# Closing step of an image: last sums ahead of the similarities, counts ahead of the maximum, centres multiplied by ScalarE

**Trace summary.** How to read it: one execution, slowest core, us unless ns; L and a number is a source line. 1 busy time by engine, 2 the same in 40 slices (tenths; PEclk the granted TensorE clock), 3 DMA queues, 4 the chain that set the end, 5 groups by cost and what they waited for, 6 DMA issues and landing times. The chain is left out here.

```text
span 3977.5 us, 94584 instructions
## 1 busy us (share of the span) xinstructions
PE 3816.2 (96%) x26630; PEld 3462.0 (87%) x26630; DVE 3620.8 (91%) x9274; ACT 3126.2 (79%) x8201; POOL 2329.1 (59%) x2602
## 2 busy tenths in 40 slices
PE   8899999999999999999999999999999999999977
PEld 8898898989989899898998989899898998989955
DVE  6899998989989899898998989999898998989976
ACT  4587887878878788787887878788787887878877
POOL 0465665656656565665656656566565665656576
PEclk9999999999999999999999999999999999999999
DMA  4566666766666666666666666666666666666655
GB/s 136 153 215 204 205 217 192 220 198 215 218 194 216 196 215 210 201 216 193 218 206 205 215 198 218 200 211 216 200 214 197 214 216 193 219 191 218 204 177 178
DMA packets 378263, 807.43 MB, mean 203 GB/s; under 512 B 49712, under 2 KB 50304, under 8 KB 378240
## 3 DMA queue, kind: packets, MB, share of 16 engines
q1 hardware_dynamic: 279168, 537.28, 43.9%
q0 software_dynamic: 99072, 269.88, 20.6%
HBM read 537.22 MB, written 269.75 MB: 203 GB/s over the span
## 5 line engine op out<-in xcount | busy, mean ns | idle before, releaser
L292 POOL DMA_INDIRECT blend<-centre_table,rows x2048 | 1977.3, 965 | 578.5 <-issue 562.4
L503 PE MATMUL sim_ps<-class_t,stage 128*128 128x80 f32 x7936 | 973.5, 277 | 4.4 <-DVE found L418 2.0
L503 PEld LDWEIGHTS sim_ps<-class_t,stage 128*128 128x128 f32 x7936 | 950.0, 196 | 9.4 <-DVE found L418 5.1
L333 ACT ACTIVATE square<-blend 128x256 bf16<-128x256 f32 x2048 | 830.2, 421 | 125.4 <-DVE blend L403 124.9
L430 DVE SCALAR_TENSOR_TENSOR blend<-blend,alpha,image 128x256 f32<-128x256 f32 x2048 | 851.1, 474 | 28.8 <-ACT alpha L338 28.8
L529 PE MATMUL conv_ps<-y_hi,w_hi 128*128 128x512 f32 x2048 | 859.9, 420 | 9.0 <-ACT y_hi L328 9.0
L320 ACT ACTIVATE result<-conv_ps,bias 128x512 f32<-128x512 f32 x1024 | 648.7, 684 | 233.9 <-PE conv_ps L534 233.8
L343 ACT ACTIVATE image<-xt_ps 128x1024 f32 (+1 forms) x495 | 509.0, 1028 | 397.5 <-PE xt_ps L515 396.3
L529 PE MATMUL conv_ps<-y_hi,w_lo 128*128 128x512 f32 x2048 | 810.9, 396 | 0.0
L403 DVE TENSOR_TENSOR blend<-blend,image 128x1024 f32<-128x1024 f32 x512 | 622.4, 1216 | 126.5 <-DMA blend<-centre_table,rows 126.5
L288 POOL COPY rows<-index 128x4 uint32 (+1 forms) x496 | 333.8, 673 | 620.4 <-PE yt_ps L494 619.8
(11 more groups left out here) (60 smaller groups left out, 3819.5 us busy)
## 6 DMA issues: line engine op xcount, KB each, us to landing
out_dram<-result SPq DMA_DIRECT2D x512, 512.0 KB
stage<-in_x_dram SPq DMA_DIRECT2D x496, 512.0 KB, 4.7
blend<-centre_table,rows POOLq DMA_INDIRECT x2048
blend<-in_x_dram SPq DMA_DIRECT2D x16, 512.0 KB, 3.7
centre_table<-centre POOLq DMA_DIRECT2D x16, 80.0 KB, 3.7
blend<-in_L_conv_fc_w_dram SPq DMA_DIRECT2D x1, 256.0 KB, 2.8
blend<-in_L_conv_centroids_dram SPq DMA_DIRECT2D x1, 80.0 KB, 1.9
bias<-in_L_conv_fc_b_dram SPq DMA_DIRECT2D x1, 1.0 KB, 2.7
```

Source lines behind the costliest of these rows:

```text
L292: pool.indirect_dma_start(blend[:, u, t, :], None, table, bass.IndirectOffsetOnAxis(rows[:, u, t:t + 1], 0)).then_inc(s_gather[u], 16)
L333: nc.scalar.activation(square[:, t], blend[:, (u + 2) % U, t], ACT.Square, accum_out=distance[:, u % 2, t:t + 1]).then_inc(s_dist, 1)
L503: last = nc.tensor.matmul(sim_ps[:, t, :], stage_of(b, u)[:, k, t * P:(t + 1) * P], class_t[:, k, :], start=(k == 0), stop=(k == KC - 1))
```

**Timings so far.**

| What | Value |
|---|---|
| time, median of 3 runs (lowest, highest) | 3976.71 us (3976.09, 3976.93) |
| the profiled execution's own time, its span | 3979.35 us, 3977.5 us |
| mean granted TensorE clock | 0.979 of full |
| busy share PE, DVE, ACT, POOL | 96%, 91%, 79%, 59% |
| idle of DVE ahead of the delta (L403), on gathers | 126.5 us |
| idle of POOL ahead of rows (L286), on the table's landing, 16 times | 51.0 us |
| centres (L443), 16 times, each | 0.48 us |
| count (L436), reciprocal (L438), each | 0.15 us, 0.16 us |
| squares (L333), 128 x 256, one with its accumulator read | about 0.4 us apart |

**Reference program.**

```python
sim = einsum('bchw,nc->bnhw', l2_normalize(features), l2_normalize(centroids))
idx = argmax(sim, axis=1)                       # a class for every pixel
mask = one_hot(idx, N, axis=1)
sum_x = einsum('bnhw,bchw->bnc', mask, features)
count = sum(mask, axis=(2, 3))[:, :, None]
cent = sum_x / maximum(count, 1.0)              # needs the whole image
delta = einsum('bnhw,bnc->bchw', mask, cent) - features
alpha = exp(-mean(square(delta), axis=1, keepdims=True))
x = features + alpha * delta
out = relu(einsum('bchw,oc->bohw', x, fc_w[:, :, 0, 0]) + fc_b[None, :, None, None])
```

**Patch.** In the closing step, TensorE issues the last sums of the image ahead of the similarities of the new block, not behind them. VectorE makes the count and the reciprocal ahead of the maximum, not behind the blend. The product of sums and reciprocal goes from VectorE to ScalarE, where it stands behind y_hi and ahead of the squares; its wait for the earlier table write goes with it. In the step that closes the first image TensorE keeps its order.

```diff
+        def closes(b, j, u):
+            return isinstance(j, int) and j == 0 and u == 0 and live(b, j, u, 1)
...
 # ScalarE, behind y_hi, ahead of the squares
+                if closes(b, j, u):
+                    act.wait_ge(s_cchain, b * 2)
+                    if behind(b, j, u, BLOCKS + 1):
+                        act.wait_ge(s_table, landed(b - 2))
+                    nc.scalar.activation(centre[:, :], sum_ps[:, 0:C], ACT.Copy, scale=count[:, 1:2]).then_inc(s_centre, 1)
...
 # VectorE, behind y_lo, ahead of the maximum
+                if closes(b, j, u):
+                    dve.wait_ge(s_sum, done(i - 1))
+                    nc.vector.tensor_scalar(count[:, 0:1], sum_ps[:, C:C + 1], 1.0, None, ALU.max).then_inc(s_cchain, 1)
+                    dve.wait_ge(s_cchain, b * 2 - 1)
+                    nc.vector.reciprocal(count[:, 1:2], count[:, 0:1]).then_inc(s_cchain, 1)
...
 # VectorE, behind the blend
-                if isinstance(j, int) and j == 0 and u == 0 and live(b, j, u, 1):
-                    dve.wait_ge(s_sum, done(i - 1))
-                    nc.vector.tensor_scalar(count[:, 0:1], sum_ps[:, C:C + 1], 1.0, None, ALU.max).then_inc(s_cchain, 1)
-                    dve.wait_ge(s_cchain, b * 2 - 1)
-                    nc.vector.reciprocal(count[:, 1:2], count[:, 0:1]).then_inc(s_cchain, 1)
-                    dve.wait_ge(s_cchain, b * 2)
-                    if behind(b, j, u, BLOCKS + 1):
-                        dve.wait_ge(s_table, landed(b - 2))
-                    nc.vector.tensor_scalar(centre[:, :], sum_ps[:, 0:C], count[:, 1:2], None, ALU.mult).then_inc(s_centre, 1)
...
 # TensorE
+                if closes(b, j, u) and not alone(b, j, u):
+                    sums(b, j, u)
                 if live(b, j, u, 0):
                     ... similarities
-                if not alone(b, j, u):
+                if not alone(b, j, u) and not closes(b, j, u):
                     sums(b, j, u)
```

**Outcome.** New time over old: 0.9669, so faster.

The changed kernel takes 3844.15 us (median of 4 runs, 3842.31 to 3846.93) against 3976.4 us: a ratio of 0.9669, 95% interval 0.9653 to 0.9686. That is 132 us less; the prediction was 3850 us in a range of 3815 to 3910 us.

What follows compares the result with a forecast made beforehand. VectorE and TensorE set the pace inside an image, the path from centres through gathers to delta at closings. Saving 4.5 us idle time plus 4 us clock, 8.5 us 15 times, gives 127 us: 3850 us, range 3815 to 3910 us.

Steps and rivals of the forecast that it cites:

- 15 closings: Steps that end an image: predicted saving of 8.5 us at each, 127 us in all.
- the closing path bounds the kernel there: At a closing, centres, table write, four gathers and delta set the pace, costing some 11 us in two parts.
- the centres come 3.5 us earlier: In the closing step, centres ready near 3534.65 instead of 3538.13; table write and gathers move by as much.
- table write and gathers land 1 us quicker on top of that: After the centres, they may land quicker by starting before the next block's load and store; given 1 us.
- 2.8 us of idle time would remain: VectorE's wait for the gathers at a closing falls from 7.3 to about 2.8 us.
- the clock would stay up: TensorE's clock behind a closing should stay up, as remaining VectorE idle time is below the 3.6 us TensorE has in hand.
- the lower clock costs 4 us: Behind a closing, one spacing of deltas is 11.24 us against 7.11 us: about 4 us more, most of it saved.
- the closing step hardly shrinks: Similarities 0.9 us later, squares about 2 us later, VectorE's 0.9 us saving used up; remaining idle time absorbs it.
- The rival that DMA traffic, and not the issue, sets the landing: At the gathers' landing: only late squares remain, 0.9 us at 15 closings, time 3990 us; no separate chance given.

**Why the prediction was right, and which of its terms were off.**

The main cause is one wait that recurs. At each of about 15 closings (the step in which an image ends) VectorE stood idle for about 7 us until the rows gathered with the new centres had landed, and behind that wait the granted clock of TensorE fell to 0.50, the 1.2 GHz level. In the changed kernel the centres are ready 3.6 us earlier. The table write and the four gathers get ahead of the stores and loads of the next blocks, the data arrive before VectorE asks for them (0.14 us of idle time a closing is left), and the clock stays at 1.00, the 2.4 GHz level. For one image, in us:

| | measured | the prediction's term |
|---|---|---|
| idle time on gathers, 6.98 to 0.14 | -6.84 | -4.5 |
| half clock behind it | -3.28 | -4 |
| closing step longer | +0.59 | nothing left over |
| one image, 242.90 to 233.37 | -9.53 | -8.5 |

The first row is read from the two traces. The second comes from a run of the kernel before with spare transposes in TensorE's two waits, in which the stall stayed and the clock did not fall (3931.4 us against 3977.1 us). The third is what remains: one image less its idle time in the changed kernel (233.23 us) less the same in that run (232.64 us); the closing step itself, read directly, grew by 0.53 us. 14 images of 9.53 us are 133 us; first and last image together give back 1 us.

The forecast time of 3850 us lies 6 us from the measured 3844 us, and part of that closeness is luck: the saving in idle time was put 2.3 us an image too low, while the saving in clock was put 0.7 us too high, the longer closing step was put at nothing, and 15 closings were counted where the gain of 9.53 us holds for 14.

- **That the closing path bounds the kernel there: right.** VectorE and TensorE were above 90% busy on average, and still 10 us of every 243 us went to a path through ScalarE, GpSimd and DMA. The average does not show it, the idle time ahead of one line does.
- **That the centres come 3.5 us earlier: right.** It was 3.6 us, by the end of VectorE's y_lo, 0.5 us for count and reciprocal, and ScalarE's 0.47 us.
- **That table write and gathers land 1 us quicker on top of that: too small.** Counted from the table write's issue, the fourth gather's data were in at 12.94 us before and at 10.15 us after, 2.8 us sooner, of which the table's own landing is 1.8 us. This was the term with the largest error: the prediction took the landings as a small supplement to the advance, and they were nearly as much. With the kernel before left as it was, and only the next store held until the table had landed, the time was 3884.4 us, 93 us less, and the idle time 2.87 us. With the changed kernel's table write delayed by 3.3 of the 3.6 us, the time was 3864.9 us, 21 us more, and the idle time 1.07 us. In that run the table write was still issued 1.11 us ahead of the store and landed in 2.0 us; in the kernel before it was issued 0.07 us ahead and landed in 3.7 us. What the earlier centres would bring without getting ahead of the store, no run shows.
- **That 2.8 us of idle time would remain: wrong, 0.14 us remained.** The landings explain 1.8 us of the difference, and 0.5 us is that VectorE asks for the data later, behind the longer closing step. The rest is that the wait which the prediction read, 7.30 us, was longer than the mean of 6.98 us.
- **That the clock would stay up: right, but the reason given for it was not put to the test.** The prediction held that 2.8 us of idle time on VectorE would leave TensorE without a wait, since it had 3.6 us in hand. With 0.14 us left this never came up. Where about that much did remain, it did not hold in full: with the store held back (2.87 us of idle time) TensorE still had waits of 1.6 to 2.2 us, and the clock fell at 2 of 14 closings; with two stores cut to 32 of 512 pixels (3.20 us) it had waits of 2.4 to 2.9 us, and the clock fell at 10 of 14.
- **That the lower clock costs 4 us: a little too high.** It was 3.3 us on average. The one closing that the prediction read had 13.7 us at the lower level, where the clock records have 10.7 us for a mean closing. The Trainium skill, page "TensorE: Matmul & The Clock Gate", section "Terms", gives as penalty the time at the lower level times the share of the clock that is taken away; for 10.7 us at half clock that is an estimate of 5.4 us. This case measured 3.3 us, and the measurement decides. Part of the difference is that TensorE stood idle in 2.5 of the 10.7 us, which a slower TensorE does not lengthen; the rest is open.
- **That the closing step hardly shrinks: right, it grew.** Its spacing went from 7.92 to 8.45 us, with VectorE waiting 0.50 us for the later similarities and 0.48 us for ScalarE. The prediction let remaining idle time absorb this; none remained, so 0.6 us is paid. It also moves the next store back by 0.7 us, out of the table write's way.
- **The rival that DMA traffic, and not the issue, sets the landing, so that nothing is gained: the mechanism was there, with the other sign.** Traffic did set part of the landing before, but the transfers that started earlier met less of it. Cutting two stores behind each closing to 32 of 512 pixels, with the centres as late as before, took the table's landing from 3.7 to 2.0 us and the time to 3910.1 us.

For transfers from different issuers at once, the Trainium skill, page "DMA: Bandwidth & Descriptors", section "Queues, rings and completion order", says that each engine takes turns between the queues that have work for it, packet by packet. The traces agree in part: at the 15th closing of the kernel before, the table's 80 KB moved between 2.0 and 3.5 us behind its issue, and 246 KB of SyncE's transfers moved in the same 1.5 us; with the store held back, the 80 KB moved between 1.0 and 2.0 us, with nothing beside them. No run here shows the turns themselves.

The order of the last sums ahead of the similarities counts for little: with it undone the time was 3852.2 us. The other 124 us come from count, reciprocal and product standing ahead of the maximum and the blend, with the product on ScalarE; which of these matters how much was not measured.

**What to carry to other kernels.**

Look for the path that is walked once per outer iteration: a kernel can be above 90% busy and lose 4% in one wait that recurs. When such a path ends in small DMAs, read what else is issued within a few microseconds of them: a 512 KB store issued 0.07 us behind an 80 KB write was behind 4.1 us of the 6.98 us of idle time here, and holding that store until the write had landed brought 93 us with two lines. And count the clock in with a stall that reaches TensorE: 7 us of idle time on VectorE cost 10 us.

**What was unexpected of the hardware.**

- An 80 KB write lands in 3.7 us when a 512 KB store and a 512 KB load are issued 0.07 and 0.7 us behind it. It lands in 1.9 to 2.0 us when the store comes 1.1 us or more behind it, and also in 2.0 us when the store still comes 0.07 us behind it but is cut to 32 of 512 pixels.
- Short waits of TensorE were enough for the lower clock level. With 26 spare transposes in the first of its two waits, the second one, of 2.8 to 2.9 us, remained, and the clock fell at all 14 closings, also at the three where nothing over 0.3 us was left of the first. With both waits filled it stayed at 1.00; filling only the second was not tried.
- Fewer microseconds at the lower level need not mean less time: 103 us in all instead of 172 us changed the time by 5 us of 3977 us, since TensorE had its own work to do in all of the stretches that were left behind the closings.
- GpSimd and VectorE did not run side by side for free: while GpSimd copied 128 x 320 bf16 seven times, VectorE's four blend instructions took 2.43 us instead of 1.67 us.
